# Order of TensorE and ScalarE work in a pipelined attention layer: a projection issued in two halves, two products and one exponential moved

## The chip, the cores and the metric

The kernel runs on one core of one Trainium2 chip. The metric is the device time of one execution in microseconds (us), the median of several runs. A profile of one execution stands beside it, with the start and length of every instruction on the five engines: TensorE (PE, its weight loads PEld), VectorE (DVE), ScalarE (ACT), GpSimd (POOL) and SyncE (SP).

## The reference

The input is `x` of shape (8, 256, 256) with a context of the same shape: eight batches of 256 rows and 256 channels. Two layers follow one another. The first has a channel attention over the context, a causal self attention with 16 heads of 16 channels behind a depthwise convolution of three taps, and a mixture of four experts chosen by argmax. The second has an attention over a memory and a mixture of eight experts. What the change touches is the self attention of the first layer, cut here to its core:

```python
h = layernorm(x, ln1_w, ln1_b)
h = causal_depthwise_conv3(h, conv_w)
q, k, v = split(h @ attn_w, 3)
q, k = rope(q), rope(k)
scores = einsum('bqhd,bkhd->bhqk', q, k) / sqrt(16), causally masked
y = einsum('bhqk,bkhd->bqhd', softmax(scores), v)
x1 = x + y @ proj_w
```

The channel attention ahead of it has a softmax of its own over products of `x` and the context; its exponentials are `channel_exp` below.

## The kernel before, in words

The first layer is a pipeline over the eight batches, written out by hand. Each engine has a function `period(n, a, r, s, e)` that lists steps in the order in which the engine issues them. One call serves up to five batches at once, each in another stage: `n` (statistics of the rows), `a` (channel attention), `r` (convolution, query/key/value product, rotation), `s` (scores, softmax, outputs) and `e` (projection, second residual, routing). A step is left out where its batch is None. There are four calls at the front, a loop of four, and four calls at the end. Below, "batch 1" to "batch 8" name the eight periods by the batch that is in stage `s`; batch 1 has nothing in stage `e` yet, batch 7 has nothing in stage `a`, and batch 8 nothing in stages `a` and `r`.

Engines meet through semaphores, and each engine works in the order written. In stage `s` the heads are in two halves, 0 and 1. TensorE turns queries and keys (`turn_queries`, `turn_keys`, line 1015), ScalarE copies each result out of PSUM (`queries_turned` line 589, `keys_turned` line 593), TensorE makes the scores of a half in three groups (`scores(half, 0..2)`, mask line 1102 and product line 1107), and VectorE takes the row maxima of each group (`peaks`, line 852). The two halves have one pair of PSUM banks each, so group n + 1 of a half waits for the maxima of its group n. The maxima go back into the query tiles, which are turned again (`turn_peaks`, line 1015) and copied (`peaks_turned`, line 597); then come the transposed scores (`scores_T`, mask line 1124, product line 1129).

Other stages are laid between. `project` (line 1165) multiplies the outputs of the batch in stage `e` by `proj_w`, in four matmuls, one for each of two row chunks and two channel chunks, which the profile records as eight; its result is read by `residual2` on VectorE, late in the period. `qkv(r, 0)` and `qkv(r, 1)` (line 1080) are six matmuls of 512 columns each, for the rotated queries and keys of batch `r`; they read the convolution as a high and a low part. VectorE's order at this place is not touched:

```python
work(a, channel_sums)      # lines 752 to 762
work(a, channel_peaks)     # lines 768, 770: e_in
work(r, conv_taps)         # line 821
work(s, peaks, 0, 0)       # line 852
work(r, conv_low)          # line 830
work(s, peaks, 1, 0)
work(s, peaks, 0, 1)
work(s, peaks, 1, 1)
work(s, peaks, 0, 2)
work(s, peaks, 1, 2)
work(r, rotate, 0)         # waits for qkv(r, 0)
```

On ScalarE `channel_exp` (line 531) waits for `e_in` of line 770, and `conv_high` (line 566) waits for the taps.

Of the kernel before, what the change touches and what calls it, by code (L numbers as in the profile page):

```python
# [33 lines left out]
P = 128  # L34
B, T, C = 8, 256, 256
N = B * T
CH = T // P
CC = C // P
# [9 lines left out]
HALVES = 2  # L48
# [12 lines left out]
ROUTE_STEPS = 10  # L61
# [41 lines left out]
def done(i, n=1, k=0):  # L103

    return i * n + k + 2


def free(i, n=1):

    return i * n + 1  # L110
# [24 lines left out]
def work(s, step, *which):  # L135

    if s is not None:
        step(s, *which)
# [7 lines left out]
def attention_layer(nc, d, g):  # L146
# [3 lines left out]
    with ExitStack() as ctx:  # L150
        every = []

        def sb(name, shape, dt=F32):
            return ctx.enter_context(nc.sbuf_tensor(name, shape, dt))
# [18 lines left out]
        proj_w = sb("proj_w", [P, CC, C])  # L173
# [56 lines left out]
        yT = sb("yT", [P, CC, T])  # L230
# [15 lines left out]
        ps_end = ctx.enter_context(nc.psum_tensor("ps_end", [P, BANK], F32))  # L246
# [261 lines left out]
        def _(act):  # L508
# [112 lines left out]
            def first_expert_high():  # L621


                act.wait_ge(g["first_raw_in"], 16 * (CC + 1))
                for half in range(HALVES):
                    act.wait_ge(lo_done[half], done(B - 1))
                    act.wait_ge(y_ps[half], done(B - 1))
                for piece in FIRST_ORDER:
                    at = place_of(0, piece)
                    nc.scalar.copy(g["high_w"][:, at], g["first_raw"][:, at.start - FIRST_AT:at.stop - FIRST_AT]).then_inc(first_high, 1)  # L630
# [18 lines left out]
            def period(n, a, r, s, e):  # L649

                work(r, conv_input)
                work(s, queries_turned, 0)
                work(r, first_tap)
                work(s, queries_turned, 1)
                work(s, keys_turned, 0)
                work(a, channel_exp)
                work(s, keys_turned, 1)
                work(r, conv_high)
                if s is None and e is not None:
                    first_expert_high()  # L660
                work(s, peaks_turned, 0)
                work(s, peaks_turned, 1)
                work(s, probs_exp, 0, 0)
                work(s, probs_exp, 1, 0)
                work(s, probs_exp, 0, 1)
                work(s, probs_exp, 1, 1)
                work(a, mix_turned)
                work(a, shift_spread)
                work(s, probs_exp, 0, 2)
                work(s, probs_exp, 1, 2)  # L670
                work(e, x2_norm)
                work(r, high_parts, 0)
                work(e, u2_turned)
                work(a, x1_norm)
                work(r, high_parts, 1)
                work(n, ctx_turned)
                work(n, x_norm)
                work(r, values)

            def weights_high():  # L680
                act.wait_ge(qkv_in, 16)
                nc.scalar.copy(qkv_parts[0][:, :, :], qkv_w[:, :, :]).then_inc(qkv_high, 1)

            pipeline(act, period, weights_high, lambda: act.wait_ge(loaded, n_loads))

        @block.vector
# [316 lines left out]
        def _(pe):  # L1003
# [152 lines left out]
                                                    start=False, stop=par == 1)  # L1156
                last.then_inc(y_ps[half], 1)

            def project(s):
                for half in range(HALVES):  # L1160
                    pe.wait_ge(y_step[half], done(s, 2, 1))
                pe.wait_ge(route, free(s, ROUTE_STEPS))
                for ch in range(CH):
                    for cc in range(CC):
                        last = nc.tensor.matmul(ps_end[:, ch * C:(ch + 1) * C], yT[:, cc, ch * P:(ch + 1) * P], proj_w[:, cc, :],
                                                start=cc == 0, stop=cc == CC - 1)
                last.then_inc(o_ps, 1)

            def turn_u2(s):
                pe.wait_ge(u2_done, done(s))  # L1170
# [23 lines left out]
            def period(n, a, r, s, e):  # L1194

                work(r, turn_x1)
                work(s, turn_queries, 0)
                work(a, channel_scores)
                work(s, turn_queries, 1)
                work(s, turn_keys, 0)  # L1200
                work(e, project)
                work(s, turn_keys, 1)
                work(s, scores, 0, 0)
                work(s, scores, 1, 0)
                work(s, scores, 0, 1)
                work(r, qkv, 0)
                work(s, scores, 1, 1)
                work(s, scores, 0, 2)
                work(r, qkv, 1)
                work(s, scores, 1, 2)  # L1210
                work(s, turn_peaks, 0)
                work(s, turn_peaks, 1)
                work(s, scores_T, 0, 0)
                work(s, scores_T, 1, 0)
                work(r, qkv, 2)
                work(s, scores_T, 0, 1)
                work(s, scores_T, 1, 1)
                work(a, turn_mix)
                work(s, scores_T, 0, 2)
                work(s, scores_T, 1, 2)  # L1220
                work(a, channel_out)
                work(r, qkv, 3)
                work(e, turn_u2)
                work(s, outputs, 0)
                work(e, router)
                work(n, turn_ctx)
                work(s, outputs, 1)
                work(e, rank)

            def weights_there():  # L1230
                pe.wait_ge(loaded, n_loads)
                pe.wait_ge(qkv_low, 1)

            pipeline(pe, period, lambda: pe.wait_ge(prepared, 1), weights_there)


# [1060 lines left out]
```

## Time and profile before

| | |
|---|---|
| median of 3 runs | 791.3 us (790.25, 791.3, 794.29) |
| the profiled execution | 789.34 us, span 787.5 us |
| mean granted TensorE clock | 0.937 of full speed |
| PE busy | 660.5 us, 84% of the span |
| PEld busy | 514.8 us, 65% |
| DVE busy | 492.2 us, 62% |
| ACT busy | 324.3 us, 41% |
| POOL busy | 244.9 us, 31% |

The busy times are of the whole span. Everything that the change touches lies in the first part of the execution: the eight periods with a batch in stage `s` run from 58.05 us, where the first of them turns its rows, to about 340 us, and the expert layer follows.

### The profile page before, as it was taken

What the parts mean: (1) busy time and instruction counts of PE and PEld (TensorE: products, weight loads), DVE (VectorE), ACT (ScalarE), POOL (GpSimd) and SP (SyncE); (2) the same over time, 40 slices, a digit from 0 to 9 for tenths busy, and PEclk for the clock granted to TensorE, in tenths of its full rate; (3) what the DMA queues carried; (4) which work ended last, traced back from release to release, by engine and by line L of the source; (5) the groups of instructions that cost most, each with busy time, mean ns of one, the idle gap of its engine ahead of it and who ended that gap; (6) DMA issues with size and microseconds to landing.
All of it is one profiled execution on the core that took longest, in us unless ns stands there. A gap on an engine that the chain in (4) does not pass through costs nothing. (4 is left out here: it accounts for less than half of the span.)

```text
span 787.5 us, 15073 instructions
## 1 busy us (share of the span) xinstructions
PE 660.5 (84%) x5000; PEld 514.8 (65%) x5001; DVE 492.2 (62%) x1145; ACT 324.3 (41%) x560; POOL 244.9 (31%) x267
## 2 busy tenths in 40 slices
PE   1458999999999998841998999998966799999995
PEld 1346767666676756531777888887854677788864
DVE  3557788888888765263465554557426677777651
ACT  2225857556484844530221222221113454545531
POOL 2232415244252432043274000027215434443200
PEclk9978999999999999575899999999977999999999
DMA  8393101010500000000892000055311111111100
GB/s 203 101 355 114 29 1 41 0 40 0 200 0 15 1 14 15 1 14 27 294 334 81 27 27 27 27 159 215 114 47 41 41 54 52 37 40 45 41 15 27
DMA packets 53000, 57.38 MB, mean 73 GB/s; under 512 B 19393, under 2 KB 48993, under 8 KB 51169
## 3 DMA queue, kind: packets, MB, share of 16 engines
q1 hardware_dynamic: 43360, 32.96, 13.8%
q0 software_dynamic: 7200, 23.07, 8.7%
q10 hardware_dynamic: 2400, 0.84, 0.5%
q8 instruction: 23, 0.38, 0.2%
q14 instruction: 17, 0.13, 0.1%
HBM read 41.39 MB, written 15.47 MB: 72 GB/s over the span
## 5 line engine op out<-in xcount | busy, mean ns | idle before, releaser
L1479 DVE TENSOR_TENSOR act_rows<-act_rows,eps 128x512 f32<-128x512 f32 x38 | 26.1, 688 | 78.4 <-PE eps L1531 61.9
L1529 PE MATMUL eps<-high_w,ehT_high 128*128 x152 | 61.2, 402 | 10.3 <-issue 5.4
L852 DVE TENSOR_REDUCE qs<-ps_att 128x4 fp32r<-128x1024 f32 (+1 forms) x48 | 57.1, 1220 | 15.8 <-PE ps_att L1107 15.8
L1530 PE MATMUL eps<-low_w,ehT_high 128*128 x152 | 60.5, 398 | 0.0
L1531 PE MATMUL eps<-high_w,ehT_low 128*128 x152 | 60.4, 398 | 0.0
L1346 POOL TENSOR_TENSOR low_w<-raw_w,high_w 128x1024 fp32r<-128x1024 f32 x18 | 43.2, 2431 | 32.2 <-DMA raw_w<-in_L_ffn_expert_wv 19.2
L1449 ACT ACTIVATE act_rows<-eps 128x512 f32<-128x512 f32 x38 | 22.8, 599 | 69.3 <-PE eps L1531 69.3
L604 ACT ACTIVATE probs<-ps_att 128x1024 f32<-128x1024 f32 x48 | 47.8, 1028 | 7.2 <-PE ps_att L1129 7.1
L450 POOL TENSOR_TENSOR qk<-rope_a,rope_b 128x512 f32<-128x512 f32 x16 | 23.1, 1443 | 89.0 <-DVE rope_b L842 89.0
L1449 ACT ACT_TABLE_LOAD x8 | 10.3, 1283 | 89.0 <-PE eps L1531 89.0
L858 DVE RECIPROCAL y_rec<-ps_att 128x256 f32<-128x256 f32 x16 | 28.1, 1757 | 29.5 <-PE ps_att L1155 29.1
L1550 PE MATMUL eps<-high_w,actT_high 128*128 x152 | 40.5, 304 | 4.0 <-issue 2.8
L597 ACT CAST qT<-ps_att 128x1024 fp32r<-128x1024 f32 x16 | 16.2, 1014 | 66.4 <-PE ps_att L1015 66.4
L1529 PEld LDWEIGHTS eps<-high_w,ehT_high 128*128 128x128 f32 x152 | 29.1, 191 | 19.1 <-issue 12.8
L1551 PE MATMUL eps<-low_w,actT_high 128*128 x152 | 38.7, 287 | 0.0
L1015 PE MATMUL ps_att<-identr,qs 128*128 128x128 f32 x256 | 29.2, 261 | 6.5 <-DVE qs L852 3.7
L479 POOL DMA_INDIRECT slots<-u,slot_now x16 | 17.1, 1070 | 55.1 <-DVE next L918 52.7
L1550 PEld LDWEIGHTS eps<-high_w,actT_high 128*128 128x128 f32 x152 | 29.4, 193 | 6.6 <-issue 6.6
L1530 PEld LDWEIGHTS eps<-low_w,ehT_high 128*128 128x128 f32 x152 | 29.1, 192 | 6.2
L1531 PEld LDWEIGHTS eps<-high_w,ehT_low 128*128 128x128 f32 x152 | 29.1, 191 | 6.1
L1401 POOL DMA_DIRECT2D high_w<-in_L_ffn_expert_proj x3 | 2.8, 930 | 97.1 <-PE eps L1554 97.1
L1080 PE MATMUL ps_qkv<-qkv_high,conv_high 128*128 128x512 f32 (+1 forms) x64 | 27.1, 424 | 6.7 <-DVE conv_low L830 6.6
(318 smaller groups left out, 1894.5 us busy)
## 6 DMA issues: line engine op xcount, KB each, us to landing
slots<-zeros SPq DMA_DIRECT2D x1, 8576.0 KB, 28.2
high_w<-in_L_ffn_expert_wv POOLq DMA_DIRECT2D x6, 1024.0 KB, 9.7
raw_w<-in_L_ffn_expert_wv POOLq DMA_DIRECT2D x6, 1024.0 KB, 14.2
high_w<-in_L_ffn_expert_proj POOLq DMA_DIRECT2D x3, 1024.0 KB, 6.3
raw_w<-in_L_ffn_expert_proj POOLq DMA_DIRECT2D x3, 1024.0 KB, 8.5
rows<-slots SPq DMA_DIRECT2D x19, 128.0 KB, 2.0
slots<-out_rows SPq DMA_DIRECT2D x19, 128.0 KB, 1.7
ctx_in<-in_ctx SPq DMA_DIRECT2D x8, 256.0 KB, 2.8
```

The source lines that it names most:

```text
L604: nc.scalar.activation(probs[half][:, n, :, :], ps_att[half][:, :, :], ACT.Exp, scale=float(HD) ** -0.5).then_inc(p_exp[half], 1)
L852: nc.vector.tensor_reduce(minus, ps_att[half][:, :, :].rearrange("p b (i k) -> p b i k", k=w), AX.X, ALU.max, negate=True).then_inc(s_max[ ...
L858: nc.vector.reciprocal(y_rec[half][:, :], weight_sums(half)).then_inc(y_step[half], 1)
L1015: last = nc.tensor.transpose(ps_att[half][:, i // 2, at:at + P].bitcast(F32R), slots[half][:, ch, 2 * i:2 * i + 2, :].rearrange("p h e -> ...
L1080: last = nc.tensor.matmul(to, conv_parts[of_conv][:, cc, ch * P:(ch + 1) * P], qkv_parts[of_w][:, cc, columns], start=cc == 0 and of_conv ...
L1346: return nc.gpsimd.tensor_tensor(low_w[:, at], raw_w[:, at], high_w[:, at].bitcast(F32), ALU.subtract)
L1449: nc.scalar.activation(act_rows[lane][:, n, :], ps[lane][:, 2 * n, :], ACT.Silu).then_inc(silu_done[lane], 1)
L1529: nc.tensor.matmul(to, hT_high[lane][:, cc, :], high_w[:, these], start=cc == 0, stop=False)
L1530: nc.tensor.matmul(to, hT_high[lane][:, cc, :], low_w[:, these], start=False, stop=False)
L1531: last = nc.tensor.matmul(to, hT_low[lane][:, cc, :], high_w[:, these], start=False, stop=cc == CC - 1)
L1550: nc.tensor.matmul(to, actT_high[lane][:, f, :], high_w[:, these(f)], start=f == 0, stop=False)
L1551: nc.tensor.matmul(to, actT_high[lane][:, f, :], low_w[:, these(f)], start=False, stop=False)
```

## The change

On TensorE the projection of batch `e` is issued in two halves, one for each row chunk: the first where the whole one stood, the second behind the first group of scores of both halves. The product `qkv(r, 0)` goes behind `scores(1, 1)`, and `qkv(r, 1)` behind `scores(1, 2)`. On ScalarE the exponentials of the channel attention go behind the second copy of turned keys. No instruction is added or taken away, and the waits are the same ones; the projection's three waits stand ahead of its first half, and its signal behind its second.

```diff
                 work(s, keys_turned, 0)
+                work(s, keys_turned, 1)
                 work(a, channel_exp)
-                work(s, keys_turned, 1)
                 work(r, conv_high)
...
-            def project(s):
-                for half in range(HALVES):
-                    pe.wait_ge(y_step[half], done(s, 2, 1))
-                pe.wait_ge(route, free(s, ROUTE_STEPS))
-                for ch in range(CH):
-                    for cc in range(CC):
-                        last = nc.tensor.matmul(ps_end[:, ch * C:(ch + 1) * C], yT[:, cc, ch * P:(ch + 1) * P], proj_w[:, cc, :],
-                                                start=cc == 0, stop=cc == CC - 1)
-                last.then_inc(o_ps, 1)
+            def project(s, ch):
+                if ch == 0:
+                    for half in range(HALVES):
+                        pe.wait_ge(y_step[half], done(s, 2, 1))
+                    pe.wait_ge(route, free(s, ROUTE_STEPS))
+                for cc in range(CC):
+                    last = nc.tensor.matmul(ps_end[:, ch * C:(ch + 1) * C], yT[:, cc, ch * P:(ch + 1) * P], proj_w[:, cc, :],
+                                            start=cc == 0, stop=cc == CC - 1)
+                if ch == CH - 1:
+                    last.then_inc(o_ps, 1)
...
                 work(s, turn_keys, 0)
-                work(e, project)
+                work(e, project, 0)
                 work(s, turn_keys, 1)
                 work(s, scores, 0, 0)
                 work(s, scores, 1, 0)
+                work(e, project, 1)
                 work(s, scores, 0, 1)
+                work(s, scores, 1, 1)
                 work(r, qkv, 0)
-                work(s, scores, 1, 1)
                 work(s, scores, 0, 2)
+                work(s, scores, 1, 2)
                 work(r, qkv, 1)
-                work(s, scores, 1, 2)
                 work(s, turn_peaks, 0)
```

## Rows read from the trace of the kernel before

**Rows 1.** Stretches: start:end, length, busy (count) of PE, PEld, DVE, ACT, POOL, PEclk, DMA share, GB/s.
```profile
68.89:78.30 9.41, 8.44 (x59) 5.60 (x59) 8.37 (x12) 2.09 (x3) 0.70 (x1) 1.00 0.01 2
101.70:111.10 9.40, 8.44 (x58) 5.61 (x59) 8.36 (x12) 2.08 (x3) 0.55 (x1) 1.00 0.01 2
136.88:146.58 9.70, 8.52 (x59) 5.60 (x59) 8.80 (x12) 2.09 (x3) 0.99 (x2) 1.00 0.00 0
172.29:183.20 10.91, 9.94 (x59) 6.56 (x59) 8.79 (x12) 2.09 (x3) 0.98 (x2) 0.84 0.00 0
208.89:218.28 9.39, 8.44 (x58) 5.59 (x58) 8.34 (x12) 2.08 (x3) 1.97 (x4) 1.00 0.60 226
243.65:254.66 11.01, 9.96 (x58) 6.42 (x58) 8.70 (x12) 2.08 (x3) 1.04 (x2) 0.85 0.00 0
278.82:288.22 9.40, 8.46 (x59) 5.62 (x59) 8.28 (x11) 2.08 (x3) 2.13 (x4) 1.00 0.00 0
```

**Rows 2.** PE in order of time, batch 5: start, length, instruction, idle before and releaser.
```profile
203.18 1.96 PE L1165 MATMUL ps_end<-proj_w,yT 128*128 128x256 f32 x8
204.79 0.99 PE L1015 MATMUL ps_att<-identr,ks 128*128 128x128 f32 x8
207.39 0.61 PE L1102 MATMUL ps_att<-maskb,identb 128*128 128x512 bf16 x2 [0.57 <-ACT kT L593]
208.89 0.39 PE L1102 MATMUL ps_att<-maskb,identb 128*128 128x256 bf16 x2 [0.30 <-DVE qs L852]
209.65 0.50 PE L1080 MATMUL ps_qkv<-qkv_high,conv_high 128*128 128x512 f32 x1
...
211.15 0.39 PE L1102 MATMUL ps_att<-maskb,identb 128*128 128x256 bf16 x2
...
214.92 0.87 PE L1015 MATMUL ps_att<-identr,qs 128*128 128x128 f32 x8
216.31 0.87 PE L1015 MATMUL ps_att<-identr,qs 128*128 128x128 f32 x8 [0.52 <-DVE qs L852]
...
218.28 0.39 PE L1124 MATMUL ps_att<-maskTb,identb 128*128 128x256 bf16 x2 [0.44 <-ACT qT L597]
```

**Rows 3.** DVE in order of time, batch 5.
```profile
202.81 0.16 DVE L752 COPY x_sum<-ps_ch 128x2 f32<-128x2 f32 x1 [0.53 <-DVE next L918]
...
205.90 1.79 DVE L821 SCALAR_TENSOR_TENSOR conv<-hT,conv_w,conv 128x256 f32<-128x256 f32 x4
207.61 1.22 DVE L852 TENSOR_REDUCE qs<-ps_att 128x8 fp32r<-128x1024 f32 x1
208.75 0.68 DVE L830 TENSOR_TENSOR conv_low<-conv,conv_high 128x512 fp32r<-128x512 f32 x1
209.35 2.35 DVE L852 TENSOR_REDUCE qs<-ps_att 128x8 fp32r<-128x1024 f32 x2
```

**Rows 4.** ACT in order of time, batch 5.
```profile
206.02 0.42 ACT L531 ACTIVATE e_out<-e_in 128x256 f32<-128x256 f32 x1 [1.18 <-DVE e_in L770]
206.34 0.99 ACT L593 CAST kT<-ps_att 128x1024 fp32r<-128x1024 f32 x1
...
215.83 1.01 ACT L597 CAST qT<-ps_att 128x1024 fp32r<-128x1024 f32 x1 [7.47 <-PE ps_att L1015]
```

**Rows 5.** DVE in order of time, batch 4.
```profile
172.15 1.12 DVE L830 TENSOR_TENSOR conv_low<-conv,conv_high 128x512 fp32r<-128x512 f32 x1
```

**Rows 6.** DVE in order of time, batches 2 and 7.
```profile
100.42 1.23 DVE L852 TENSOR_REDUCE qs<-ps_att 128x8 fp32r<-128x1024 f32 x1 [0.36 <-PE ps_att L1107]
...
277.53 1.23 DVE L852 TENSOR_REDUCE qs<-ps_att 128x8 fp32r<-128x1024 f32 x1 [1.96 <-PE ps_att L1107]
```

**Rows 7.** Stretches around a fall of the clock, and one without; columns as in rows 1.
```profile
170.00:172.60 2.60, 1.70 (x16) 0.79 (x14) 2.56 (x5) 1.36 (x2) 1.48 (x3) 1.00 0.00 0
172.60:176.05 3.45, 3.45 (x11) 2.32 (x10) 2.94 (x3) 0.00 (x0) 0.13 (x1) 0.51 0.00 0
302.30:305.70 3.40, 1.87 (x40) 1.38 (x33) 2.63 (x7) 1.60 (x2) 0.00 (x0) 1.00 0.00 0
```

## The prediction

> **What bounds the kernel now.** I read the page first: TensorE is busy 84% of the span, and nothing else comes near. So I took the eight periods with a batch in stage s, in TensorE's order of time, and looked for where TensorE stands still. In a full period that is a handful of places, all of them between the turned keys and the second transposed scores. Batch 5 shows them [rows 2]: 0.57 us ahead of scores(1, 0), for the copy of the turned keys; 0.30 ahead of scores(0, 1), for the first row maxima; 0.52 ahead of the second turn of the peaks; 0.44 ahead of the second group of transposed scores. From 218.28 on TensorE runs without a wait, so a microsecond by which that second group (call it T) comes later is one by which the period ends later. What the change is worth is therefore read from when T starts, batch by batch.
>
> Next, what sets the start. VectorE works from 202.81 to the first maxima at 207.61 in one stretch: channel sums, channel peaks, taps [rows 3]. TensorE had the scores for these maxima long before, and scores(0, 1) starts at 208.89, just after they end. So in batch 5 VectorE's own chain, which the change leaves alone, sets the start of scores(0, 1); the 0.57 and 0.30 ahead of it are slack, and filling them with a projection buys nothing. ScalarE's order says the same: the exponentials wait 1.18 for e_in and hold up the copy of the keys [rows 4], but an earlier copy only brings scores(1, 0) forward, and VectorE isn't ready for it. Batches 1, 3, 4 and 6 look like batch 5. In batches 2 and 7 VectorE waits 0.36 and 1.96 for the first scores instead [rows 6], so there TensorE sets the start.
>
> From scores(0, 1) to T it takes 9.39 to 9.41 us in batches 1, 2, 5 and 7, 9.70 in batch 3, and 10.91 and 11.01 in batches 4 and 6, where the mean clock is 0.84 and 0.85 [rows 1].
>
> **What the change removes, adds and moves.** No instruction is added, so all of it is waiting. First the order with the clock left out.
>
> The moved exponentials: 0.42 us [rows 4], now behind the second copy; conv_high waits for the taps anyway, and the sums that read the exponentials come behind all the maxima. Cost nothing; the cover is ScalarE's idle time, 7.47 us ahead of the copy of the peaks [rows 4], and without it 0.42 a batch.
>
> The projection: eight recorded matmuls in 1.61 us, 203.18 to 204.79, so 0.80 a half [rows 2]. The second half goes into the slack ahead of scores(0, 1); TensorE has the same work to do by 208.89 as before, so that start stays. Its reader, the second residual, comes on VectorE behind all the maxima and the rotation. Cost nothing; without that slack 0.80 a batch.
>
> The two products are the point. One takes 1.50 us, 209.65 to 211.15 [rows 2]. Before, the first covered the wait for the maxima that scores(1, 1) needs. Now scores(1, 1) stands directly behind scores(0, 1), and those maxima come late, because VectorE makes the low part of the convolution between: first maxima at 207.61, low part at 208.75, second maxima at 209.35, 1.22 long as the first ones were, so done at 210.57 [rows 3]. With 0.06 for the release (207.61 + 1.22 = 208.83 against 208.89) scores(1, 1) starts at 210.63. TensorE is through with scores(0, 1) at 209.65: it stands still for 0.98 us.
>
> The skill bears on that wait: "TensorE: Matmul & The Clock Gate" in the Trainium skill, section "Part 3: Packing small matmuls", says that matmuls keep program order, start and end. The trace agrees: scores(1, 1) began at 211.15, behind the product's last matmul, though its maxima were done at 210.57 by the sum above. Could the product slip past the waiting group, the cost below would vanish.
>
> Behind the gap TensorE has work without a wait: scores(1, 1) 0.75, first product 1.50, two groups 0.75 each (as 9.39 less the rest has them, 214.92 - 211.15 = 3.77 for three groups and a product), second product 1.50. Their maxima are made meanwhile. So turn_peaks(0) starts 5.27 after scores(1, 1) does. From it to ScalarE's copy is 0.91 (214.92 to 215.83), two copies of 1.01 back to back take 1.92 with 0.10 of overlap (as 206.02 + 0.42 against 206.34), and 0.05 the release [rows 2, 4]. T starts 8.15 after scores(1, 1). Before, the second product lay ahead of the last group and was covered by the maxima; now it lies between that group and the turn, on the path.
>
> T after the change, counted from scores(0, 1): 0.76 + gap + 8.15 = 8.91 + gap. Against 9.39 it breaks even at a gap of 0.48.
> - Batches 1 and 5: gap 0.98, so 9.89; +0.48 and +0.50.
> - Batches 3, 4 and 6: the low part takes about 1.12 instead of 0.68 [rows 5], so gap 1.42 and 10.33. Batch 3 had 9.70: +0.63. Batches 4 and 6 would have had the same without the slow clock: +0.63 each.
> - Batch 2: scores(1, 1) at 100.42 + 1.14 + 0.60 + 1.22 + 0.06 = 103.44 if the maxima stay. They can come 0.36 earlier, since the half projection that leaves takes its 0.80 off TensorE's path: 103.08. T at 111.23 against 111.10: +0.13.
> - Batch 7: the maxima at 277.53 - 0.80 = 276.73, scores(1, 1) at 279.75, T at 287.90 against 288.22: -0.32.
> - Batch 8 has no products; half a projection goes into its waits. Between -0.5 and 0; I take -0.2.
>
> Sum: 0.98 + 1.89 + 0.13 - 0.32 - 0.2 = +2.5 us. From below it is +0.4, if the low part takes 0.68 in every batch (batches 3, 4 and 6 then lose 0.19 each) and batches 2 and 7 gain 0.5 each; from above +3.5, if batches 2, 7 and 8 lose 0.2 each.
>
> Then the clock. In batch 4 TensorE was busy 1.70 of 2.60 us before 172.60, and from there to 176.05 the granted clock was 0.51, that is the lower of its two levels, 1.2 of 2.4 GHz [rows 7]. Batches 4 and 6 took 1.21 and 1.31 longer than batch 3 [rows 1]; I put that down to the low clock. Batch 5 had nearly the same waits and kept its clock. After the change the same 0.87 of waiting lies directly ahead of scores(0, 1), and 0.98 to 1.42 directly behind it: 1.9 to 2.3 us in about 3, twice what came before either fall. But the clock also stayed up at 302.30 to 305.70, with PE busy 1.87 of 3.40 [rows 7]; that stretch held other matmuls. How many of batches 1, 3, 4, 5 and 6 will fall: from none to five. I take three or four, nearer to what came before the falls than to the one stretch without. What a fall costs: 1.2 as in batch 4 at least; at most half of 3.45, or 1.7, when the low stretch is full of matmuls, as the new order has it behind the gap. I take 1.5, so 3.5 x 1.5 = 5.2, from 0 to 8.5. The two falls of before are in the profiled time: -2.5.
>
> The skill has a rule against such an order: the same page, section "A second HAM failure mode: psum-queue depth-cycling", says that short idles between groups of matmuls, repeated often enough, make the clock swing between its levels. Batches 4 and 6 agree, the stretch at 302.30 doesn't. By that rule all five batches fall, 7.5 instead of 5.2, and the forecast would be 2.3 higher; by the count of before, two fall, and it would be 2.2 lower.
>
> Sum against the profiled execution: 789.34 + 2.5 - 2.5 + 5.2 = 794.5. The median of the runs is 2.0 above that execution, and I carry it along: 796.5.
>
> **The rivals.** Faster or slower counts from 0.5%, 4 us here, about what a measurement of this kernel can tell from no change.
>
> Forecast: wait for the second maxima, and more falls of the clock. 796.5; its own range, from two falls at 1.2 (789.34 + 2.5 - 2.5 + 2.4 + 2.0) to five at 1.7, is 793.7 to 799.8. Chance 0.58.
>
> Rival 1, the clock stays out of it: the order costs its 2.5 and at most two batches fall. 789.34 + 2.5 - 2.5 + 2.0 is 791.3 with none, 794.3 with two; I put it at 793. For it: batch 5 kept its clock. Against it: the idle doubles. Chance 0.22.
>
> Rival 2, the other side: the moved copy is what sets the start. If the copy of the keys, earlier by the exponentials' 0.42 and the half projection's 0.80, also brings the first maxima forward, the gap shrinks as in batch 7. It decides at a gap of 0.48: below, every batch gains, -0.3 in seven batches, and the two falls go: 789.34 - 2.1 - 2.5 + 2.0 = 786.7. For it: TensorE does wait 0.57 for that copy. Against it: VectorE has no idle time from 202.81 to those maxima [rows 3]; its chain would have to end 0.5 earlier, and nothing in the change starts it earlier. Chance 0.11.
>
> Rival 3, nothing comes of it: the order's cost is at its low bound, and as many batches fall as before. 789.34 + 0.4 + 2.0 = 791.7. Chance 0.09.
>
> **How the numbers follow.** The predicted time is the forecast's, 796.5. The range reaches down past rival 1 towards rival 2 and up past five falls: 788.5 to 800.5, with rival 2's lower part and a small tail above left out. Slower by over 0.5%, above 795.3: some 0.7 of the forecast and a little of rival 1, 0.44. Faster, below 787.3: most of rival 2, 0.09. The rest, 0.47, is within.
>
> **What the profile after would show.** In batch 5: scores(0, 1) as long after the first maxima's start as before (1.28), no wait ahead of the second copy of keys, a wait of about 1 us ahead of scores(1, 1) for the maxima, no wait at the second turn of the peaks, and T 9.9 after scores(0, 1) at full clock. In batches 3, 4 and 6 a wait of about 1.4. Stretches at the low clock behind that wait in three or four batches. I am wrong if scores(1, 1) finds its maxima ready, or if the first maxima start earlier than 4.8 us after the channel sums do; the clock is the term that I trust least.

## The result, and the profile after

The changed kernel takes 801.91 us (median of 4 runs, 797.99 to 808.53) against 792.75 for the kernel before, timed with it: a ratio of 1.0109, with a 95% interval from 1.0069 to 1.0148. In a second set of runs it took 800.53 (12 runs) against 794.33 (29 runs): 1.0082, from 1.0051 to 1.0112. It is slower, the way the forecast went, and by more than its range allowed: 796.5 was forecast, from 788.5 to 800.5. The profiled execution took 797.99 us, its span is 796.1, its mean granted TensorE clock 0.922 against 0.937.

First the order of work, in a batch in which the clock stayed up. This is TensorE in order of time in batch 5 of the changed kernel, with the columns of [rows 2].

```profile
209.23 1.10 PE L1165 MATMUL ps_end<-proj_w,yT 128*128 128x256 f32 x4
...
212.09 0.60 PE L1102 MATMUL ps_att<-maskb,identb 128*128 128x512 bf16 x2
213.22 1.13 PE L1165 MATMUL ps_end<-proj_w,yT 128*128 128x256 f32 x4
214.91 0.39 PE L1102 MATMUL ps_att<-maskb,identb 128*128 128x256 bf16 x2 [0.56 <-DVE qs L852]
216.65 0.39 PE L1102 MATMUL ps_att<-maskb,identb 128*128 128x256 bf16 x2 [0.91 <-DVE qs L852]
217.40 0.50 PE L1080 MATMUL ps_qkv<-qkv_high,conv_high 128*128 128x512 f32 x1
...
220.42 0.51 PE L1080 MATMUL ps_qkv<-qkv_high,conv_high 128*128 128x512 f32 x1
...
221.93 1.48 PE L1015 MATMUL ps_att<-identr,qs 128*128 128x128 f32 x16
223.84 0.39 PE L1124 MATMUL ps_att<-maskTb,identb 128*128 128x256 bf16 x2 [0.43 <-ACT qT L597]
224.75 0.39 PE L1124 MATMUL ps_att<-maskTb,identb 128*128 128x256 bf16 x2
```

And VectorE over the same batch, as in [rows 3]:

```profile
208.83 0.16 DVE L752 COPY x_sum<-ps_ch 128x2 f32<-128x2 f32 x1 [0.53 <-DVE next L918]
...
211.93 1.79 DVE L821 SCALAR_TENSOR_TENSOR conv<-hT,conv_w,conv 128x256 f32<-128x256 f32 x4
213.64 1.22 DVE L852 TENSOR_REDUCE qs<-ps_att 128x8 fp32r<-128x1024 f32 x1
214.77 0.68 DVE L830 TENSOR_TENSOR conv_low<-conv,conv_high 128x512 fp32r<-128x512 f32 x1
215.37 3.48 DVE L852 TENSOR_REDUCE qs<-ps_att 128x8 fp32r<-128x1024 f32 x3
219.78 2.36 DVE L852 TENSOR_REDUCE qs<-ps_att 128x4 fp32r<-128x1024 f32 x2 [0.93 <-PE ps_att L1107]
```

The wait for the keys that stood ahead of scores(1, 0) in [rows 2] is gone, and so is the one ahead of the second turn of the peaks. But scores(0, 1) starts 1.27 us after the first maxima, as before (1.28), because the first maxima start 4.81 after the channel sums do (213.64 - 208.83), as before (207.61 - 202.81 = 4.80): VectorE's chain sets that start, and the half projection in front of it filled slack. The new wait stands ahead of scores(1, 1): it starts at 216.65, 1.74 after scores(0, 1), when the low part and the second maxima are through. T, the second group of transposed scores, comes 9.84 after scores(0, 1) instead of 9.39.

Next the same for all batches. This is the view of stretches from scores(0, 1) to T for batches 1 to 7 of the changed kernel, with the columns of [rows 1]: the figure behind each stretch is the distance, the third from the right is the clock.

```profile
70.19:81.46 11.27, 9.84 (x58) 6.59 (x59) 8.92 (x12) 1.97 (x3) 1.26 (x1) 0.85 0.01 1
105.03:114.24 9.21, 8.39 (x59) 5.62 (x58) 8.22 (x11) 1.97 (x3) 1.13 (x1) 1.00 0.01 2
140.02:151.78 11.76, 9.88 (x58) 6.28 (x59) 9.47 (x13) 1.97 (x3) 1.71 (x2) 0.85 0.00 0
177.48:189.22 11.74, 9.86 (x58) 6.25 (x59) 9.53 (x13) 1.97 (x3) 1.71 (x2) 0.85 0.00 0
214.91:224.75 9.84, 8.40 (x58) 5.62 (x58) 8.84 (x12) 1.97 (x3) 2.56 (x4) 1.00 0.56 208
250.12:261.82 11.70, 9.92 (x58) 6.44 (x59) 9.18 (x12) 1.97 (x3) 1.61 (x2) 0.85 0.00 0
285.94:295.07 9.13, 8.38 (x59) 5.61 (x58) 8.06 (x11) 1.98 (x3) 2.70 (x4) 1.00 0.00 0
```

Four of the five batches whose start VectorE sets (1, 3, 4 and 6) have a mean clock of 0.85; in [rows 1] there were two, 4 and 6. Around the fall in batch 3 the view of stretches shows what TensorE did before it:

```profile
140.10:143.50 3.40, 2.05 (x14) 1.23 (x15) 3.40 (x4) 0.00 (x0) 0.36 (x1) 1.00 0.00 0
143.50:147.00 3.50, 3.50 (x13) 1.75 (x11) 1.31 (x2) 0.00 (x0) 0.00 (x0) 0.51 0.00 0
```

Busy 2.05 of 3.40 us, then 0.51, the lower of the two levels, while TensorE is busy all the time: the same picture as in [rows 7].

T of batch 7 comes at 295.07 against 288.22 in [rows 1], 6.85 later. Of that, 1.3 us were there when batch 1 began (its first turn of rows is at 59.36 against 58.05). The order ahead of that point is the same in both kernels; what differs is the clock in one stretch, in the kernel before and then in the changed one, with the columns of [rows 1]:

```profile
51.00:54.00 3.00, 2.75 (x19) 2.47 (x19) 1.73 (x4) 1.19 (x5) 1.27 (x1) 1.00 1.05 351
```

```profile
51.00:54.00 3.00, 3.00 (x13) 2.73 (x13) 0.95 (x3) 1.20 (x5) 1.26 (x1) 0.57 1.05 352
```

I leave these 1.3 us out of the order's cost, but it isn't shown that they have nothing to do with the change: in this stretch the clock was down, at 0.50 to 0.67, in all nine profiled executions of kernels with the split projection, here and below, and in two of the five others. Whether that is chance is open. Behind batch 7, batch 8 comes at a lower clock in part, and later parts of the program bring the span's difference to 8.6.

### The profile page after: what moved, and what is told of

It is laid out like the page before. It is cut to its first block and busy times, and to the rows that moved or that the text cites. A ratio compares the mean times of both kernels' runs of the same rounds, so it can differ in the third digit from the quotient of the medians.

```text
span 796.1 us, 15073 instructions
## 1 busy us (share of the span) xinstructions
PE 666.0 (84%) x5000; PEld 517.5 (65%) x5001; DVE 492.5 (62%) x1145; ACT 323.7 (41%) x560; POOL 244.8 (31%) x267
## 5 line engine op out<-in xcount | busy, mean ns | idle before, releaser
L1533 PE MATMUL eps<-high_w,ehT_low 128*128 x152 | 62.0, 408 | 0.0
L1451 ACT ACT_TABLE_LOAD x8 | 10.3, 1283 | 89.2 <-PE eps L1533 89.2
L1102 PE MATMUL ps_att<-maskb,identb 128*128 128x256 bf16 (+1 forms) x96 | 24.1, 336 | 10.3 <-DVE qs L852 10.1
L2202 PE MATMUL ps_moe<-down_w,hid 128*128 128x256 f32 x128 | 31.3, 387 | 1.6 <-DVE hid L2026 1.6
```

The costliest lines, as they stand in the source:

```text
L1451: nc.scalar.activation(act_rows[lane][:, n, :], ps[lane][:, 2 * n, :], ACT.Silu).then_inc(silu_done[lane], 1)
L1533: last = nc.tensor.matmul(to, hT_low[lane][:, cc, :], high_w[:, these], start=False, stop=cc == CC - 1)
L2202: nc.tensor.matmul(to, hid[:, j, ch * P:(ch + 1) * P], w["down"][:, j, :], start=j == 0, stop=False)
```

## The experiments

"Before" in the ratios is the kernel before, run on the same chip in the same set.

**The changed kernel once more.** No edit.

> The changed kernel once more, to see what differs from one execution to the next. Theory A: outside the low clock the distances from scores(0, 1) to T repeat to 0.1 us, while the number of falls and their places differ; three to five of batches 1 and 3 to 6 fall; ratio 1.007 to 1.014. Rival D (the slower executions have another cause than the clock, such as a late transfer): the distances differ at full clock, or the loss is outside the eight periods.

Measured: 800.53 us, ratio 1.0082 (1.0051 to 1.0112). In all five of these batches the clock fell this time, and not all falls were of one length. Stretches from scores(0, 1) to T of batches 1 to 6, and then three stretches one behind the other in batch 1:

```profile
70.29:84.32 14.03, 12.60 (x58) 8.14 (x59) 10.70 (x16) 1.97 (x3) 2.26 (x2) 0.64 0.01 2
107.91:117.13 9.22, 8.39 (x60) 5.61 (x58) 8.22 (x11) 1.98 (x3) 1.13 (x1) 1.00 0.01 2
142.91:156.11 13.20, 11.32 (x58) 7.32 (x59) 10.98 (x15) 1.97 (x3) 2.71 (x3) 0.74 0.00 0
181.83:193.57 11.74, 9.86 (x59) 6.59 (x59) 9.36 (x12) 1.98 (x3) 1.55 (x2) 0.85 0.00 0
219.26:230.62 11.36, 9.93 (x59) 6.52 (x59) 8.84 (x12) 1.98 (x3) 2.55 (x4) 0.85 0.48 180
255.99:267.66 11.67, 9.88 (x59) 6.33 (x59) 9.25 (x13) 1.98 (x3) 1.62 (x2) 0.85 0.00 0
...
71.60:75.00 3.40, 2.97 (x10) 2.06 (x11) 2.73 (x3) 0.00 (x0) 0.00 (x0) 0.50 0.02 5
75.00:78.40 3.40, 3.40 (x15) 1.70 (x14) 0.96 (x1) 0.00 (x0) 0.00 (x0) 0.50 0.00 0
78.40:81.80 3.40, 3.40 (x15) 2.53 (x11) 3.29 (x8) 0.00 (x0) 0.53 (x1) 0.50 0.00 0
```

In batch 1 the clock stayed low for some 10 us, though TensorE was busy without a break from 75.00 on. Where the clock stayed up the distance repeats (9.22 against 9.21 in batch 2), and scores(1, 1) starts at the same place in every batch. Rival D falls: the two executions differ by the number and the length of falls, and behind T of batch 7 the second was the shorter one, 498.1 us to the end of its span against 501.0.

**The waits filled, both and the second alone.** Extra matmuls of 128 columns go into a bank that the next product overwrites; the results are not used.

```diff
+            def keep_busy(s, count):
+                pe.wait_ge(val_done, free(s))
+                for n in range(count):
+                    nc.tensor.matmul(ps_qkv[:, 1, 0:P], identb, identb, start=True, stop=True)
...
                 work(e, project, 1)
+                work(r, keep_busy, 8)
                 work(s, scores, 0, 1)
+                work(r, keep_busy, 14)
                 work(s, scores, 1, 1)
```

The second kernel has the 14 alone.

> The changed kernel with 8 small extra matmuls of 128 columns ahead of scores(0, 1) and 14 ahead of scores(1, 1), in every batch that has a product; their results are overwritten and not used. They fill TensorE's two waits and delay nothing by more than 0.1 us. Theory A with the clock: the distance from scores(0, 1) to T stays at 9.9 in batches 1 and 5 and 10.3 in batches 3, 4 and 6, no fall of the clock is left in batches 1 to 7, and only the order's 2.5 us remain, less the two falls that the kernel before had: ratio 0.998 to 1.004. Rival C (the idle time isn't what brings the clock down, or the loss over the batches is not the clock's): three to four falls stay, ratio 1.008 or more.

> The changed kernel with the 14 extra matmuls ahead of scores(1, 1) alone; the wait ahead of scores(0, 1) stays empty; results overwritten. If the second, longer wait brings the clock down: no falls or one, T at 9.85 and 10.3, ratio 0.998 to 1.004, as with both filled. If the first wait does as much: two or more falls stay, ratio 1.004 to 1.010.

Measured: with both filled 792.75 us, ratio 0.9993 (0.9960 to 1.0026), with the second alone 792.99 us, 0.9998 (0.9968 to 1.0027). Batches 1, 3, 4, 5 and 6 with both filled, from scores(0, 1) to T:

```profile
70.68:80.51 9.83, 9.29 (x73) 6.41 (x73) 8.84 (x12) 1.97 (x3) 1.27 (x1) 1.00 0.00 0
...
139.93:150.19 10.26, 9.28 (x72) 6.40 (x73) 9.27 (x12) 1.97 (x3) 1.54 (x2) 1.00 0.00 0
175.91:186.17 10.26, 9.28 (x73) 6.41 (x73) 9.27 (x12) 1.98 (x3) 1.56 (x2) 1.00 0.00 0
211.86:221.68 9.82, 9.28 (x72) 6.42 (x73) 8.84 (x12) 1.98 (x3) 2.55 (x4) 1.00 0.57 211
247.05:257.22 10.17, 9.27 (x72) 6.40 (x73) 9.18 (x12) 1.98 (x3) 1.60 (x2) 1.00 0.00 0
```

In these batches the scores wait exactly as long as in the changed kernel (scores(1, 1) 1.73 to 2.18 after scores(0, 1)), but TensorE isn't idle in that time, the clock is 1.00 in all of them, and the loss is gone. In batches 2 and 7 the 14 matmuls outlast the wait: scores(1, 1) starts 1.54 after scores(0, 1) instead of 1.12 and 1.03, a delay of over the 0.1 us expected. Beside the changed kernel of the same set the gain is 800.53 - 792.75 = 7.8 us, which I put down to the falls. It also gives each batch's wait without a fall: 9.8 and 10.2 to 10.3, against 9.4 and 9.7. With the second wait alone filled no batch from 1 to 7 falls either, though TensorE stands idle for 0.55 to 0.79 us ahead of scores(0, 1) in batches 1 and 3 to 6. So the first wait alone brings no fall there; the second is needed. Rival C is out.

**The products alone, both and one at a time.**

```diff
                 work(s, scores, 0, 1)
-                work(r, qkv, 0)
                 work(s, scores, 1, 1)
+                work(r, qkv, 0)
                 work(s, scores, 0, 2)
-                work(r, qkv, 1)
                 work(s, scores, 1, 2)
+                work(r, qkv, 1)
```

That is both, from the kernel before; the first alone has the upper pair of lines moved, the second alone the lower pair.

> The kernel before with only the two products moved; the projection stays whole and the exponentials stay where they were. Theory A (the loss is the wait for the second maxima ahead of scores(1, 1) and the falls of the clock behind it): that wait is 0.9 us in batches 1 and 5, 1.3 in batches 3, 4 and 6, and about 0.5 to 0.9 in batches 2 and 7, which have no half projection in front of it; three to four falls of the clock behind it; ratio to the kernel before 1.008 to 1.013. Rival B (the loss is in the split projection and the moved exponentials, or in stages that the change doesn't touch): ratio 0.998 to 1.004.

> The kernel before with only the first product moved behind scores(1, 1). Theory A: scores(1, 1) waits 0.9 to 1.35 for the second maxima as in the changed kernel, and the last maxima are late as well, since both products stand ahead of scores(1, 2): T at about 10.4 in batches 1 and 5 and 10.8 in batches 3, 4 and 6 at full clock, with three to five falls: ratio 1.010 to 1.018. Rival E: T near 9.4 and no more falls than before, ratio 0.998 to 1.004.

> The kernel before with only the second product moved behind scores(1, 2). Theory A: the first product still covers the maxima that scores(1, 1) needs, so scores(1, 1) comes 2.25 after scores(0, 1) as before; scores(1, 2) then waits about 0.65 for its maxima, and T comes at about 9.55 instead of 9.40 (9.85 in batch 3). Falls of the clock as in the kernel before, none to two; ratio 1.000 to 1.005. Rival E (the second product's place on the path to the turn is what costs): T 0.5 or more later in each batch, ratio 1.006 or more.

Measured: both 808.97 us, ratio 1.0146 (1.0083 to 1.0210); first alone 809.26 us, 1.0223 (1.0184 to 1.0261); second alone 793.22 us, 1.0000 (0.9975 to 1.0026). With both, all seven batches fell, batches 1 and 2 for some 10 us each; that is more than the three or four expected, since without the half projection batches 2 and 7 wait as long as batch 5, and the ratio is above the 1.013 expected at most. With the first alone six fell, where three to five were expected, and the ratio is above its 1.018 as well; the distance in batch 7, at full clock, is the 10.4 expected. With the second alone the distance is 9.49 where the clock stays up (9.55 expected) and two batches fell, as in the kernel before. The stretches, with both: batch 2; with the first alone: batch 7; with the second alone: batch 1.

```profile
105.88:119.95 14.07, 12.65 (x58) 8.20 (x59) 10.75 (x15) 1.98 (x3) 2.27 (x2) 0.64 0.01 1
```

```profile
293.27:303.65 10.38, 8.51 (x58) 5.59 (x59) 8.28 (x11) 2.08 (x3) 2.12 (x4) 1.00 0.00 0
```

```profile
68.54:78.03 9.49, 8.39 (x59) 5.63 (x59) 9.07 (x13) 1.98 (x3) 1.27 (x1) 1.00 0.01 2
```

So the first product carries the loss, and rival E is out; the second costs 0.1 us a batch, too little to be measured in the total.

**The other two parts alone and together.** From the kernel before, with the products in their old places. The split alone has the second of these diffs (and the new `project`), the exponentials alone the first, the third kernel both.

```diff
                 work(s, keys_turned, 0)
+                work(s, keys_turned, 1)
                 work(a, channel_exp)
-                work(s, keys_turned, 1)
```

```diff
-                work(e, project)
+                work(e, project, 0)
                 work(s, turn_keys, 1)
                 work(s, scores, 0, 0)
                 work(s, scores, 1, 0)
+                work(e, project, 1)
                 work(s, scores, 0, 1)
```

> The kernel before with the projection alone in two halves; exponentials and products stay. Theory A: T as before in batches 1 and 3 to 6, scores(1, 0) still waits for the keys behind the exponentials; ratio 0.996 to 1.002. If it is the moved exponentials that made the two together 0.25% faster: 1.000 or more.

> The kernel before with the exponentials alone behind the second copy of the turned keys. Theory A: scores(1, 0) comes up to 0.5 us earlier in batches 1 and 3 to 6, scores(0, 1) and T don't move; the wait ahead of scores(0, 1) grows by as much; as many falls as before; ratio 0.998 to 1.002. Rival H (the copy of the keys sets the start): T up to 0.5 us earlier in these batches, ratio 0.995 to 0.998.

> The kernel before with the projection in two halves and the exponentials moved; the two products stay. Theory A: the start of scores(0, 1) is VectorE's, so nothing is won in batches 1 and 3 to 6; batch 2 comes 0.3 us later, batch 7 the same; zero to two falls of the clock; ratio 0.998 to 1.003. Rival B: ratio 1.006 or more.

Measured: split alone 799.16 us, ratio 1.0050 (1.0013 to 1.0087), a miss; exponentials alone 791.28 us, 0.9981 (0.9947 to 1.0016), as expected, though three batches fell in its profiled execution, one more than in the kernel before; together 791.72 us, 0.9975 (0.9947 to 1.0002). With the split alone three batches fell in the profiled execution, 1, 3 and 5. In batch 3 the half projection, taken from ahead of the second turn of keys, leaves the copy of the keys stuck behind the exponentials, and the wait ahead of scores(1, 0) grows to 1.36 us:

```profile
139.31 0.61 PE L1102 MATMUL ps_att<-maskb,identb 128*128 128x512 bf16 x2 [1.36 <-ACT kT L593]
```

In batches 4 to 6 it is 1.26 to 1.29. The other half projection, behind those scores, then has no slack to fill: in batches 4 and 6, which kept their clock, scores(0, 1) starts 6.7 us after the channel sums instead of 6.1, and T comes 0.3 to 0.4 later after them than with the exponentials moved as well, though the distance between the two is only 9.39. That T would stay as before was the miss. What the falls add is argued and not shown: batch 1, which has no projection, fell too, and batches 4 and 6 did not fall behind 1.29 us of waiting.

With the exponentials out of its way that wait is gone, and no batch fell (distances 9.38 to 9.40, and 9.60 to 9.69 in batches 3, 4 and 6). With the exponentials alone scores(0, 1) keeps its place behind the channel sums in batch 5 (6.07 against 6.08); the earlier copy only lengthens the wait for the maxima, which was 0.30:

```profile
210.69 0.39 PE L1102 MATMUL ps_att<-maskb,identb 128*128 128x256 bf16 x2 [0.81 <-DVE qs L852]
```

Rivals B and H are out; together these two parts of the change are harmless.

**The cause of the wait taken away.** The changed kernel with one step of VectorE moved.

```diff
                 work(s, peaks, 0, 0)
-                work(r, conv_low)
                 work(s, peaks, 1, 0)
+                work(r, conv_low)
                 work(s, peaks, 0, 1)
```

> The changed kernel with one step of VectorE moved: the low part of the convolution behind the maxima of scores(1, 0) instead of ahead of them. Theory A: those maxima end 0.6 (1.04 in batches 3, 4 and 6) earlier, so scores(1, 1) starts 1.15 after scores(0, 1) instead of 1.73 and 2.18, T comes at 9.3 in batches 1 and 5 and at 9.3 to 9.7 in the others, where the product may wait for the low part; with the shorter wait none to two falls of the clock; ratio 0.996 to 1.003. Rival F (the wait is for something else than VectorE's order, or the falls don't depend on its length): scores(1, 1) stays at 1.73 and 2.18 or three and more falls stay, ratio 1.006 or more.

Measured: 790.65 us, ratio 0.9969 (0.9946 to 0.9993). TensorE in batch 5, and then the stretches from scores(0, 1) to T of batches 3, 5 and 7:

```profile
206.74 0.39 PE L1102 MATMUL ps_att<-maskb,identb 128*128 128x256 bf16 x2 [0.60 <-DVE qs L852]
207.87 0.39 PE L1102 MATMUL ps_att<-maskb,identb 128*128 128x256 bf16 x2 [0.31 <-DVE qs L852]
```

```profile
136.89:146.11 9.22, 8.39 (x58) 5.62 (x59) 8.83 (x12) 1.98 (x3) 1.55 (x2) 1.00 0.00 0
206.74:215.97 9.23, 8.40 (x59) 5.62 (x59) 8.84 (x12) 1.98 (x3) 2.55 (x4) 1.00 0.62 231
274.67:283.51 8.84, 8.32 (x59) 5.61 (x58) 8.06 (x12) 1.98 (x3) 2.69 (x4) 1.00 0.00 0
```

scores(1, 1) starts 1.13 after scores(0, 1) (1.15 expected), the wait is 0.31, T comes at 9.22 in batches 1 and 3 to 6 alike, and the clock is 1.00 in them. With this one step moved the new order is faster than the kernel before, by 0.3%. Rival F is out.

**Fillings put into better orders.** First the kernel before with the split, the exponentials and 8 extra matmuls.

```diff
                 work(e, project, 1)
+                work(r, keep_busy, 8)
                 work(s, scores, 0, 1)
                 work(r, qkv, 0)
```

> The kernel before with the projection split, the exponentials moved and 8 extra matmuls of 128 columns ahead of scores(0, 1), whose results are overwritten; the products stay in their places. Theory A: the distances to T are those of the kernel before (9.40, 9.70), the first wait is filled, so no fall of the clock in batches 1 to 7 and none of the 1.3 to 4.6 us that one costs: ratio 0.993 to 0.998. Rival C: as many falls as in the kernel before, ratio 0.998 to 1.003.

Then the kernel with the low part moved, its waits filled, in batch 8 as well.

```diff
+            def keep_last(s, r, count):
+                if r is None and s is not None:
+                    pe.wait_ge(val_done, done(s))
+                    for n in range(count):
+                        nc.tensor.matmul(ps_qkv[:, 1, 0:P], identb, identb, start=True, stop=True)
...
                 work(e, project, 1)
+                work(r, keep_busy, 8)
                 work(s, scores, 0, 1)
+                work(r, keep_busy, 4)
                 work(s, scores, 1, 1)
                 work(r, qkv, 0)
+                keep_last(s, r, 10)
                 work(s, scores, 0, 2)
+                keep_last(s, r, 5)
                 work(s, scores, 1, 2)
                 work(r, qkv, 1)
+                keep_last(s, r, 5)
                 work(s, turn_peaks, 0)
                 work(s, turn_peaks, 1)
+                keep_last(s, r, 6)
                 work(s, scores_T, 0, 0)
+                keep_last(s, r, 4)
                 work(s, scores_T, 1, 0)
```

> The changed kernel with the low part of the convolution behind the maxima of scores(1, 0), and with extra matmuls of 128 columns in TensorE's waits, whose results are overwritten or not used: 8 ahead of scores(0, 1) and 4 ahead of scores(1, 1) in batches 1 to 7, and 10, 5, 5, 6 and 4 in the waits of batch 8. Theory A: T stays 9.2 after scores(0, 1); in batch 8 the clock stays up, and the time from there to the layer's last routing is 34.3 us, as where the projection alone was split, instead of 38.4: ratio 0.988 to 0.995. Rival G (batch 8 falls for another reason, or the extra matmuls delay what they stand before): 38 us there, ratio 0.996 to 1.001.

Measured: the first 791.36 us, ratio 0.9976 (0.9953 to 0.9999), no fall in batches 1 to 7, and no more than split and exponentials give without the filling (0.9975). The second 783.68 us, 0.9886 (0.9839 to 0.9933), the fastest of all. From T of batch 8 to the layer's last routing, first without the filling, then with it:

```profile
316.73:355.13 38.40, 21.69 (x207) 13.96 (x206) 15.10 (x32) 16.03 (x20) 13.09 (x9) 0.68 0.02 8
```

```profile
318.07:352.36 34.29, 17.15 (x208) 11.79 (x206) 15.55 (x33) 15.77 (x20) 13.42 (x9) 0.83 0.03 9
```

34.29 as expected, at a mean clock of 0.83 instead of 0.68. The ratio speaks against rival G. But this is one trace of each kernel, and the split and the exponentials together took 34.24 there with nothing filled; that it was the fillings in batch 8 which won these 4.1 us is likely and not shown.

## Why the prediction was wrong, point by point

- **What sets the start of scores(0, 1).** It held: 1.27 after the first maxima, which start 4.81 after the channel sums. The projection's second half costs and wins nothing in batches 1 and 3 to 6, as long as the exponentials are moved with it.
- **The exponentials.** They were costed at nothing, and alone they are nothing (0.9981, interval over 1). But what the move is for was overlooked: where they stayed, the split let the copy of the keys behind them set the start of scores(0, 1), with T 0.3 to 0.4 later in batches 4 and 6 and a ratio of 1.0050.
- **The wait ahead of scores(1, 1).** Forecast 0.98 and 1.42; the trace shows scores(1, 1) starting 1.73 and 2.18 after scores(0, 1), which less the group's 0.76 is 0.97 and 1.42. Moving the low part on VectorE shows that it makes the difference: 1.13.
- **The order's cost.** The distances at full clock are 9.83 and 10.26, against 9.89 and 10.33 in the forecast; batch 7 comes out 0.31 ahead (from one T to the next 33.25 against 33.56; forecast 0.32), batch 2 even (32.78 against 32.80; forecast +0.13). Counted so, from T to T and less each fall, batches 1 to 7 make about +2.1 (0.42 - 0.02 + 0.56 + 0.55 + 0.44 + 0.47 - 0.31), where the forecast's terms made 2.7. One detail was off: the wait for the copied peaks stands ahead of the first group of transposed scores, not the second.
- **The clock: the step that failed, by its size.** The idle time ahead of the falls was less than forecast, 0.55 to 0.66 us ahead of scores(0, 1) where 0.87 was carried over. Yet the term "a fall costs 1.2 to 1.7, I take 1.5, three or four fall, 5.2" was too small. The price of a short fall was right: against the filled kernel batches 1, 3, 4 and 6 lost 1.44, 1.50, 1.48 and 1.53. But the upper bound was not one. I took the longest low stretch of [rows 7] for the longest there is; in the second set batch 1 stayed low for some 10 us and lost 4.20 (14.03 against 9.83), batch 3 lost 2.94 (13.20 against 10.26). The five falls there sum to 11.7 (4.20, 2.94, 1.48, 1.54, 1.50), over the 8.5 that I had as the most possible. In the two profiled executions the term is 6.0 and 11.7, by the medians with and without the fillings 7.8.
- **The level: the other term that was too small.** I carried 2.0 us from the profiled execution to the median, from three runs. Over 29 runs in each of the three later sets the kernel before has a median of 793.1 to 794.3, so that step should have been 4 to 5. From the first layer's last routing to the end, in stages that no edit here touches, the fourteen profiled executions took 428.0 to 435.5 us, and the one of the kernel before was among the fastest. It took 428.3 at a mean clock of 0.95, the slowest, that of the second product alone, 435.5 at 0.92. With 4.4, the order at 2.1 and the mean of the two clock terms, 8.8, the sum is 789.3 + 2.1 - 2.5 + 8.8 + 4.4 = 802.1, against 801.91 and 800.53 measured. That it comes so close is in part luck: for the two profiled executions by themselves the sum without a level is 794.9 and 800.6, against 797.99 and 800.85, so about 3 us and 0.2 were left to the level in them. Of the 5.4 us by which the forecast fell short, the clock has 2.6 to 3.6 and the level 2.4 by this count.
- **Short idles.** The Trainium skill, "TensorE: Matmul & The Clock Gate", section "A second HAM failure mode: psum-queue depth-cycling", says that short idles between groups of matmuls, when they are frequent enough, make the clock swing between its levels. As the prediction applied it, all five batches were to fall; four and five did. The trace agrees with it in these batches (0.51 from 143.50 on, behind waits of 0.66 and 1.35 us). The fillings show the idle time to be the cause here: the same waits with TensorE at work cost no clock. But not every such wait brings a fall: batch 5 of the changed kernel kept 1.00 behind 0.56 and 0.91.
- **The rivals.** Rival 1 (the clock stays out of it) falls by the filled waits, rival 2 (the copy of the keys sets the start) by the 4.81 and by the exponentials alone, which leave the start of scores(0, 1) where it was and T at 9.41 in batch 5. Rival 3 asked for as many falls as before; there were four and five, against two in the one trace of the kernel before.

What stays open: why some falls last some 10 us and others 3.5 behind the same waits. The executions differ in it, and no run here tells what decides. Nor does the length of one wait decide whether the clock falls at all: with the split alone batches 4 and 6 kept it behind 1.29 us ahead of scores(1, 0), and with the exponentials alone batches 3, 4 and 6 lost it behind 0.74 to 0.86 ahead of scores(0, 1). The median of the kernel before over its first three runs was 2 to 3 us under that of the later sets; why is open too.

## What to carry to other kernels

Before moving work out of a wait on TensorE, ask what the wait is for: filling slack ahead of a group that another engine's chain holds back buys nothing, and the work that is taken away from a real wait elsewhere opens it. Cost an idle gap twice, once as time and once as clock, and don't take the longest fall in one trace for an upper bound; here the gaps cost some 2 us and the clock behind them 6 to 12. When a wait can't be removed, keeping TensorE at work in it can take back the loss (here to 0.9993 of the kernel before); better is to shorten it on the engine that makes it (here the order of two steps on VectorE, 0.9969).

## What the runs showed that I had not expected

The low clock can outlast the wait ahead of it: in batch 1 of the second set TensorE was busy 3.40 of 3.40 us in two stretches running, at 0.50. Extra matmuls with results that nobody reads made the program faster: 22 more per batch took the changed kernel from 800.53 to 792.75 us, and with the low part moved and other fillings, in batch 8 as well, the kernel before is beaten by 1.1%. And of two parts of a change that are harmless together (0.9975) one can hurt alone: the split without the moved exponentials was 0.5% slower.
